# Nested conditions around the quads of a mixture-of-experts loop, and the pad fill as one run per partition

**Profiler page.** The page is one execution under the profiler, slowest core; times in us unless marked ns, Lnnn a source line. Parts: engine busy times, 40 slices in busy tenths (PEclk is TensorE's granted clock), DMA queues, the critical chain, the costliest instruction groups (busy, mean ns, idle before and its releaser), DMA issues.

```text
span 395.8 us, 8373 instructions
## 1 busy us (share of the span) xinstructions
PE 284.7 (72%) x1487; PEld 224.4 (57%) x1488; DVE 261.4 (66%) x712; ACT 175.8 (44%) x421; POOL 172.5 (44%) x186
## 2 busy tenths in 40 slices
PE   0014799696049999996699998599999977869400
PEld 0002554355039888885588886497878866744100
DVE  4999599834026888873688886477888867460046
ACT  1645743101015667664275665355766655440000
POOL 6006004003777777772777777643333433130000
PEclk9999999989557999999699999989999999798855
DMA  6999999997665776897467798877875659973002
GB/s 225 345 295 300 317 294 300 296 289 244 210 205 154 247 241 199 247 314 232 152 204 248 237 271 253 258 222 228 244 207 156 184 149 341 417 258 118 3 2 106
DMA packets 54002, 91.17 MB, mean 230 GB/s; under 512 B 6173, under 2 KB 42825, under 8 KB 53068
## 3 DMA queue, kind: packets, MB, share of 16 engines
q1 hardware_dynamic: 34044, 56.01, 47.7%
q10 hardware_dynamic: 12816, 15.36, 14.4%
q0 software_dynamic: 7104, 19.45, 12.8%
HBM read 46.85 MB, written 46.57 MB: 236 GB/s over the span
## 4 chain that ended last, share of the span: by engine, by line
issue 21%; SPq 20%; DMA 19%; PE 19%; POOL 13%; DVE 4%; DVEq 2%; POOLq 1%; ACT 1%; ACTq 0%
SPq L383 17%; POOL xs L520 11%; PE bank L1144 8%; PE bank L1183 6%; DMA rows<-xs 5%; DMA xs<-rows 5%; DMA d_ring<-w_down 4%; DVE x L980 2%; PE bank L1169 2%; DMA early_c<-w_gu 2%; PE bank L1138 2%; DMA xs<-xw,sidx 2%; SPq L387 1%; SPq L390 1%; DMA ys<-early,home 1%
## 5 line engine op out<-in xcount | busy, mean ns | idle before, releaser
L538 POOL DMA_INDIRECT ys<-early,home x84 | 88.3, 1051 | 87.8 <-DVE early L971 66.4
L1183 PE MATMUL bank<-d_ring,early_c 88*128 x336 | 90.7, 393 | 2.1 <-issue 1.6
L520 POOL DMA_INDIRECT xs<-xw,sidx x64 | 66.3, 1037 | 43.5 <-issue 43.5
L337 DVE TENSOR_TENSOR gu_lo<-early_c,gu_hi 128x704 fp32r<-128x704 f32 x87 | 76.9, 884 | 1.5 <-ACT gu_hi L333 1.1
L333 ACT ACTIVATE gu_hi<-early_c 128x704 fp32r x87 | 68.0, 782 | 8.9 <-SPq L394 8.9
L1183 PEld LDWEIGHTS bank<-d_ring,early_c 88*128 88x128 f32 x336 | 59.7, 195 | 12.2 <-issue 5.9
L1144 PE MATMUL bank<-gu_hi,r_hi 128*128 128x352 f32 x170 | 64.1, 377 | 0.3 <-DVE r_lo L343 0.3
L646 ACT ACTIVATE early_c<-bank 88x256 f32<-88x256 f32 x84 | 31.9, 380 | 58.8 <-PE bank L1169 58.3
L343 DVE TENSOR_TENSOR r_lo<-bank,r_hi 128x256 fp32r<-128x256 f32 x86 | 36.1, 420 | 32.5 <-ACT r_hi L315 26.4
L1144 PE MATMUL bank<-gu_hi,r_lo 128*128 128x352 f32 x170 | 56.8, 334 | 0.0
L1144 PE MATMUL bank<-gu_lo,r_hi 128*128 128x352 f32 x170 | 56.7, 334 | 0.0
(11 more groups left out here) (215 smaller groups left out, 278.1 us busy)
## 6 DMA issues: line engine op xcount, KB each, us to landing
xs<-rows SPq DMA_DIRECT2D x17, 1348.0 KB, 18.8
rows<-xs ACTq DMA_DIRECT2D x89, 168.5 KB
early_c<-w_gu SPq DMA_DIRECT2D x37, 352.0 KB, 4.2
d_ring<-w_down SPq DMA_DIRECT2D x36, 176.0 KB
late<-ys SPq DMA_DIRECT2D x2, 1024.0 KB, 8.2
xc<-ys SPq DMA_DIRECT2D x2, 1024.0 KB, 12.8
ys<-early,home POOLq DMA_INDIRECT x84
xc<-x SPq DMA_DIRECT2D x2, 512.0 KB, 4.6
```

The costliest lines, as they stand in the source:

```text
L337: v.tensor_tensor(gu_lo[:, b:b + 1, :], gu_ring[:, bass.ds(nth % R, 1), :], gu_hi[:, b:b + 1, :].bitcast(fp32), ALU.subtract).then_inc(glo ...
L520: pool.indirect_dma_start(out=xs, out_offset=bass.IndirectOffsetOnAxis(ap=sidx[:, c, at:at + 1], axis=0), in_=xw[:, c, :], in_offset=None, ...
L538: pool.indirect_dma_start(out=ys, out_offset=bass.IndirectOffsetOnAxis(ap=home[:, place:place + 1], axis=0), in_=y[:, place, :], in_offset ...
L1183: ins = pe.matmul(OB[b][:, 0:H], iT[:, b, s, :], d_ring[:, place, s, :], start=(s == 0), stop=(s == 1))
```

**Starting point.**

| what | before |
|---|---|
| median of 3 runs | 399.12 us |
| the profiled execution | 397.64 us |
| its span | 395.8 us, granted clock 0.911 |
| TensorE matmul, VectorE, ScalarE, GpSimd busy | 284.7, 261.4, 175.8, 172.5 us |
| fill of xs: first issue, last issue, last landing | 7.2, 74.1, 93.2 us |
| GpSimd's first scatter into xs | 94.27 us, idle 24.18 us before it |
| TensorE's first matmul on a loaded row | 109.58 us, idle 14.05 us before it, waiting for the row |
| granted clock in 60 to 74, 93 to 110, 110 to 130, 130 to 150 us | 1.00, 0.70, 0.65, 1.00 |
| VectorE between its last quad and the first L980 | 26.09 us idle, put down to issue; nine gaps of 1.7 to 3.4 us in it |

**Computes.**

```python
# x: (4, 256, 256) f32 = 1024 tokens of 256; ctx: (4, 256, 256)
x = x + quantised_matmul(layernorm(x), ctx)       # blockwise fp8 quantise-dequantise, one matrix per batch
h = layernorm(x)
scores = sigmoid(h @ gate_w.T)                    # 64 experts in 8 groups
topk_idx = top_k(masked(scores + bias), 8)        # 4 best groups, then 8 experts per token
cw = 2.5 * scores[topk_idx] / sum                 # weights
for e in range(64):                               # Wg, Wu: (176, 256), Wd: (256, 176)
    y += ((silu(h @ Wg[e].T) * (h @ Wu[e].T)) @ Wd[e].T) * cw[:, e]
x = x + y + shared_expert(h)                      # shared expert of width 352
```

**Change tried.** Two things. First, the conditions of the quads of one block, which stood one behind the other, are nested: the condition of quad n + 1 stands inside that of quad n, in all four loops (TensorE, ScalarE, VectorE, GpSimd). As quads are in order, the quads that run are the same. VectorE's wait on y_back is written with i instead of a register of its own. Second, in the fill each partition's 8 rows of the ring go to 8 neighbouring rows of xs (10784 B in one run) and no longer to rows 128 apart (8 runs of 1348 B); the 17 DMAs carry the same bytes, and all pad rows are alike.

```diff
+        def while_below(eng, first, count, low, quads, quad):
+            def from_nth(n):
+                if n < count:
+                    i = (first + n).with_bounds(min_val=low, max_val=QUADS - 1)
+                    with eng.If(i < quads):
+                        quad(i, n, first)
+                        from_nth(n + 1)
+            from_nth(0)
+
         def loop_over_quads(eng, quads, quad):
             with eng.Fori(0, QUADS, BLOCK) as first:
                 with eng.If(first < quads):
                     with eng.Fori(first, first + BLOCK, 2) as pair:
-                        for n in range(2):
-                            i = (pair + n).with_bounds(min_val=0, max_val=QUADS - 1)
-                            with eng.If(i < quads):
-                                quad(i, n, pair)
+                        while_below(eng, pair, 2, 0, quads, quad)
         def loop_over_y(eng, quads, quad):
             for n in range(Y_QUADS):
                 quad(n, n, None)
             with eng.Fori(Y_QUADS, -(-QUADS // Y_QUADS) * Y_QUADS, Y_QUADS) as first:
-                for n in range(Y_QUADS):
-                    i = (first + n).with_bounds(min_val=Y_QUADS, max_val=QUADS - 1)
-                    with eng.If(first + n < quads):
-                        quad(i, n, first - Y_QUADS + n)
+                while_below(eng, first, Y_QUADS, Y_QUADS, quads, quad)
...
-            pads = xs[:, :].rearrange("(a r p) n -> a p r n", p=P, r=RING)
+            pads = xs[:, :].rearrange("(a p r) n -> a p r n", p=P, r=RING)
             for a in range(FILLS):
                 sp.dma_start(pads[a, :, :, :], rows[:, :, :]).then_inc(filled, 16)
...
-                    if before is not None:
-                        v.wait_ge(y_back[r], before * 16 + 16)
+                    if first is not None:
+                        v.wait_ge(y_back[r], (i - Y_QUADS) * 16 + 16)
```

More of the change, by code:

```diff
@@ L528, in _, with quad @@
             quads = quads_of(pool)
-            def quad(i, n, before):
+            def quad(i, n, first):
                 for r in range(R):
                     place = n * R + r
-                    if n > 0 or before is not None:
+                    if n > 0 or first is not None:
                         pool.wait_ge(y_back[r], i * 16)
```

**Forecast.** The prediction put two distant stretches on the chain of waits, the fill and VectorE's end after its last quad: 399.1 - 16 - 10 = 373 us, range 364 to 388.

**Outcome.** Faster: a run takes 9.5% less time than it did.

| what | before | after |
|---|---|---|
| median | 399.90 us (10 runs, 398.45 to 404.39) | 364.26 us (10 runs, 360.02 to 368.30) |
| ratio to before | 1 | 0.9055, 95% interval 0.9005 to 0.9105 |
| the profiled execution, its span | 397.64, 395.8 us | 360.38, 358.5 us |
| granted clock | 0.911 | 0.938 |
| GpSimd's first scatter into xs | 94.27 us | 75.67 us |

The kernel became 9.5% faster, which is 37.8 us of 399.9. The ratio compares fast runs alone, leaving out executions in the chip's slower state that the medians take in, so it says a little more than the 35.6 us between them. Everything up to the last slot moved by 18.0 us and the gap behind it shrank by 19.2 us; that is the 37.3 us between the two spans.

The account below looks back on a forecast made before the run.

Parts of the forecast that it names:

- the fill: Start of the kernel: runs of 10.8 KB move at 380 to 410 GB/s, the scatter starts 18 us earlier; 16 us counted.
- the end: VectorE after its last quad: nested, one failed condition per pass replaces six; 10 us less before L980.
- The loop backs of 3.4 us and one jump per pass stay.: VectorE after its last quad: these costs remain despite nesting, so only 10 us go and L980 begins at about 371.
- side case that only the end counts: Whole kernel: if the fill keeps its rate, only the shorter VectorE end gains, giving 389 us; no chance of its own.
- TensorE's first slot: TensorE after the shared expert: its first slot moves from 109.6 to about 96 us.
- a higher clock: TensorE, 93 to 130 us: without the 14 us idle gap the clock of 0.65 to 0.70 stays higher, some 4 us.
- the last rank's rows near 180 us: Rows the slots wait for near 180 us: they move earlier by the same 18 us as the scatter's start.
- The loops between: The other loops: conditions that pass cost what they did, so no gain or loss was counted.
- The other side: Fill: long packets fill engines less well, 250 GB/s, ending 16 us later and eating the end's 10; 405 us, slower 0.04.

**Why the prediction was right and where it failed.**

The forecast was 373 us, 364 to 388. Measured were 364.26 us as the median, and 361.4 by the ratio on 399.12: right in direction and in both places, and beyond the lower end in size. Two causes make the outcome, in nearly equal parts. Writing the 128 x 8 pad rows of each DMA in runs of 10784 B instead of 1348 B brings everything up to the last slot 18.0 us forward; the nested conditions cut VectorE's idle time behind the last slot from 26.09 to 6.88 us, 19.2 us. With the nesting alone the kernel took 0.947 of the time before, with the fill alone 0.960, and the product is 0.909 against 0.9055 for both. The larger part of the miss is at the end (19.2 us for 10 forecast), the smaller in the fill (18.0 for 16).

**The step that failed: "The loop backs of 3.4 us and one jump per pass stay."** VectorE's six conditions of a block stand in a loop; once the quads have run out, each pass is only jumps over code that does not run, and the loop back. The prediction left the loop backs and one jump per pass in, took 10 us off the end and had VectorE start its adds about 16 us behind the last slot. Measured were 19.2 us off and a gap of 6.88. It read the gaps one by one, as a price of each jump, and struck out those whose condition went away. But their price hangs on what else the pass visits. After the change two dear steps are left, 1.84 us out of the first failed condition and 3.54 us for the loop back; every later jump between the same two places takes 0.25 us. Before, a pass went through more places far apart in the code, and the far jumps between them were dear in every pass: nine gaps of 1.71 to 3.37 us, and 11 packets of instructions in that stretch against 3 after. With the six nested as two groups of three, which adds one far place to a pass, seven gaps of 2.47 to 4.26 us stood there, 24.0 us idle in all, and again 11 packets. What is shown is that in this loop two far places stay cheap once visited and three do not; that the time goes into fetching code is read from the packets. The same step was wrong in the prediction's side case that only the end counts, 389 us: with the nesting alone the kernel took 0.947 of the time before, which is 378 on 399.12.

The Trainium skill, in "Runtime: NRT & Kernel Launch", section "Instruction fetch mechanics", says that an engine's instruction memory holds two blocks and that a taken branch to a block outside them waits for a DMA fetch. The traces agree: with two places in a pass a repeated jump cost 0.25 us, with three 2.5 to 4.3.

**The fill: right, and its rate a little too small.** The prediction had the fill at 380 to 410 GB/s instead of 301 and landed at 72 to 77 us, and GpSimd's scatter into xs, which waits for it, near 76. Measured were 420 GB/s, a landing at about 68, and a scatter at 75.67, held by the places written at 74.35. The guess came from planes that the kernel before reads at up to 417 GB/s in runs of 8 KB, and it held. That packet size is the main lever was tested: with runs of 2696 B the fill ran at 388 GB/s, with 1348 B in neighbouring rows at 340, as it stood before at 305, all from 14 to 60 us. The part from 305 to 340 is owed to the places or to the way in which the DMAs were cut, and stays open. The scatter started at 94.27 us before, at 86.62 with neighbouring rows of 1348 B, 76.16 with runs of 2696 B and 75.67 with the long runs: from 2696 B on the places hold the scatter and the rate no longer counts.

The Trainium skill's "DMA: Bandwidth & Descriptors", section "Where 436 GB/s comes from", gives 435 GB/s as the ceiling of the SBUF side and about 358 as that of HBM for one core, and says that the HBM side binds between HBM and SBUF. Here the fill wrote 420 GB/s from SBUF to HBM with one core at work; the measurement decides, and the lower of the two figures did not bind.

**What the shift was worth: 18.0 us for 16 forecast, and by another road.** The sum took 13.6 us from TensorE's first slot, about 4 from a higher clock, and something off. The first slot did come 13.0 us earlier. The clock gained as well, though not at once. In both kernels the granted clock fell from 1.00 to 0.50, the 1.2 GHz level: before at 100 us, in TensorE's idle gap of 14.05 us, and after at 99 us, in its first slot, behind waits of 1.65, 0.37 and 0.28 us. It was back at 1.00, the 2.4 GHz level, from 124 us before and from 110 us after, in each case while TensorE worked on slots without a pause. So the granted clock is 0.70 over 93 to 110 us in both kernels, but 1.00 instead of 0.65 over 110 to 130. The window around TensorE's first slots, before and after:

```profile
93.00:110.00 17.00, 2.95 (x14) 2.17 (x12) 2.84 (x5) 1.47 (x2) 12.12 (x12) 0.70 0.63 216
```

```profile
93.00:110.00 17.00, 10.84 (x44) 8.80 (x44) 7.12 (x14) 4.17 (x10) 13.04 (x14) 0.70 0.74 239
```

After the length of the window the columns are the busy times of TensorE's matmuls, its weight loads, VectorE, ScalarE and GpSimd, each with its instructions, then the granted clock, the DMA share and GB/s. TensorE is busy for 10.84 us instead of 2.95, at the same mean clock.

But neither term was on the path. VectorE has a ring of 24 slots to write y into, and before the 25th it must wait until the first has been stored to ys. GpSimd makes those stores, and only when its scatter into xs has landed. The last issue of the scatter with its landing, and VectorE's wait, before and then after:

```profile
178.94 6.37 DMA xs<-xw,sidx
...
189.72 0.21 DVE L968 TENSOR_SCALAR home<-rows 128x1 int32 x1 [7.34 <-DMA ys<-early,home]
```

```profile
161.92 5.45 DMA xs<-xw,sidx
...
172.43 0.21 DVE L973 TENSOR_SCALAR home<-rows 128x1 int32 x1 [4.22 <-DMA ys<-early,home]
```

In both kernels the 24 slots were full before that, so what the first slots gained in start and clock ended in this wait. The scatter takes 90 to 92 us from its first instruction to its last landing, in the kernels before and after and with either part alone, and its start and its landing (185.31 to 167.37 us) moved by 18.6 and 17.9 us. The prediction did name the last rank's rows near 180 us, moving by 18 us, and that holds; that its 13.6 and 4 us for the slot and the clock add up to nearly the same is luck.

**The loops between: as said, no change that shows.** From the last landing of the scatter to VectorE's last slot it is 168.8 us before (185.31 to 354.10) and 168.7 after (167.37 to 336.11); with the nesting alone it is 169.9 and with the fill alone 171.7, so that the agreement to 0.1 us is chance and a change under some 3 us would not be seen.

**The other side, 405 us with a fill slower in long packets,** had no support in any run: every step up in packet size raised the rate (340, 388 and 422 GB/s with 1348 B in neighbouring rows, 2696 B and 10784 B).

**What to carry to other kernels.**

Look for what an engine does behind its last real instruction: 26 us of a 396 us span were conditions that fail and loop backs, on the engine that ends the kernel, and no instruction stood there. In a loop whose trip count is known late, let a pass that has nothing to do visit as few places far apart in the code as can be; judge such jumps by the whole pass, not one at a time. And give a bulk write longer runs where the layout allows, up to the point where something else holds its reader: where all rows are alike, which row goes where is free to choose. Then ask which wait the earlier start ends in: here the first slots gained 13 us and a higher clock, and both ended in a full ring that waited for GpSimd.

**What was not expected of the hardware.**

- A far jump on VectorE costs 1.7 to 4.3 us or 0.25 us, and one more far place in the pass turned all of the cheap ones into dear ones (gap 6.88 us with two places, 24.0 with three, 26.09 with the six conditions one behind the other). TensorE, in a loop with conditions of its own, was idle only 2.01 us before its last adds, and 1.55 with them nested.
- Writes from SBUF to HBM ran at 420 GB/s in packets of 10784 B, 388 at 2696 B, 340 and 326 at 1348 B, and 305 to 314 at 1348 B in the old form, with the DMA engines full all along; a line through the two long sizes, an estimate, is 11 ns and 0.037 ns per byte for a packet, and gives 352 GB/s at 1348 B.
- The granted clock fell from 1.00 to 0.50 at 99 us after as at 100 us before, though TensorE's gap before its first slot had shrunk from 14.05 to 1.65 us. What the earlier rows changed is how long it stayed at 0.50: about 10 us instead of 24.
